# A graph layer with an expert layer on one core: W_out applied to the features, fp32 features by tile pairs, edge digits on VectorE

## The chip, the cores and the metric

The kernel runs on one core of a Trainium2 chip. The metric is the device time of one execution in microseconds (us). Engines: TensorE (PE; PEld is its weight load), VectorE (DVE), ScalarE (ACT), GpSimd (POOL) and the queue engine SyncE (SP). Each engine works through its own list in order; semaphores order them among each other.

## The reference, cut to what matters

3125 nodes with 256 features, 103,125 edges sorted by destination (each node has a loop edge). Layer norm, a graph layer with six diffusion steps, a residual, layer norm again, a top-2 router over 8 experts with two weight layers each, and a residual.

```
def _linear_diffusion(h, src, dst, k=6):            # gamma is 0
    inv_deg = 1.0 / clip(segment_sum(1, dst), 1.0)
    out = term = h
    for i in range(1, k + 1):
        term = segment_sum(term[src], dst) * inv_deg[:, None] / float(i)
        out = out + term
    return out
def _L0_gnn_ref(h, src, dst, W_in, b_in, W_out, b_out):
    x = silu(h @ W_in.T + b_in)
    x = _linear_diffusion(x, src, dst)
    return x @ W_out.T + b_out
x = x + _L0_gnn_ref(layernorm(x), ...)
x = x + _L0_ffn_ref(layernorm(x), ...)              # top-2 of 8 experts, gelu between W1 and W2
```

The diffusion acts on nodes and W_out on features, so the two commute: W_out may be applied before or after the diffusion.

## The kernel before, in words

**Tiles.** The nodes lie as 25 tiles (T) of 125 (NP); a tile is a column of the node table. The adjacency is built as dense 125 x 125 blocks in `adj`, in five groups r of 25 windows. For each window VectorE makes a one-hot comparison (`one_hots`, L1038, 125 x 2560), TensorE multiplies the one-hots of the two end points (`windows`, L1535, ten products) and ScalarE copies the counts into `adj` (`window`, L760).

**The opening** runs up to the first one-hot of group r = 1.
- VectorE compares every 25th destination with the window bounds (33 comparisons `above`, L926); TensorE counts them with 165 products of one column (L1481); VectorE turns the counts into start rows; GpSimd fetches the edges with five indirect DMAs (L587) and makes their digits: which window, which row, which column (L594 to L605, the last five an equality for the degrees, L605).
- ScalarE's queue loads W_in, b_in and x. VectorE takes W_in's largest values (the scale of an fp16 split), the layer norm statistics of the 25 tiles, and the scale; TensorE transposes W_in; ScalarE and VectorE split it into a high and a low fp16 part. Square root on ScalarE, a Newton step on VectorE.
- *Features*, tile by tile: VectorE normalises (L991), TensorE transposes (L1499, fp32), ScalarE and VectorE split the transposed tile in two fp16 parts (L733, L998), TensorE makes two bias products and six of 256 columns (L1508 to L1512), ScalarE does Silu and the high part (L742, L744), VectorE the low part (L1005), and SP writes h to DRAM.
- After all features: VectorE's last two operations on the digits (L1019, L1021), 20 key transposes (L1522), key copies (L751, L1027), the 25 one-hot windows of group 0, and the degrees (a reduction, L1071).

**The middle.** Groups 1 to 4 are mixed with the first diffusion step (L1561). Then steps 1 to 4 (L1583): for a tile, 25 products of 512 columns, ScalarE's read `t_hi`, VectorE's sum, h from DRAM, and a split for the next step.

**The last step** is a pipeline over tiles, written as one body per tile m on every engine (`last_step`; the first two and the last groups of five are unrolled). In body m, TensorE makes the 25 products of tile m (L1629), the transposes of xn2 (L1670) and logits (L1679) of older tiles, then W_out of tile m-2 (`graph_out`, L1649) and the transposes of vfin of tile m-1 (`v_T`, L1657). VectorE, in order: logits of m-10, x1 and statistics of m-3 (L1229 to L1235), at u = 2 of each five the root's Newton step (L1240 on), normalising of m-7 (L1252, L1255), low part of m-8 (L1260), a part of the expert weights (L1270), the sum of tile m (L1275) and vfin (L1283); after tile 4 the scales of the expert layer (L1183 to L1210). GpSimd adds beta to m-7 (L670), then the bias to the loaded x of m-1 (L673). ScalarE, in order: weights (L821), root (L835), high part of m-7 (L840), read of tile m (L845), copies (L850, L828), weight DMAs (L867). Products may start on tile m once VectorE has summed tile m-2. Routing, experts and the residual follow.

## Time and profile before

| | us |
|---|---|
| median of 3 runs | 1413.45 (1411.33 to 1417.82) |
| the profiled execution | 1415.04 |
| its span, first to last instruction | 1413.3 |

The rows below come from this one profiled execution. L-numbers are lines of the kernel before. In the order of time a row gives the start, the busy time of so many (x) instructions, engine, line, operation, what it writes and reads, and in brackets how long the engine had been idle and what ended it. A product's row holds its way through the pipeline, so that products in a row end sooner than their sum; spacings are taken from chain rows, which hold no overlap.

### The profile page before, as it was taken

The page shows a single profiled execution, that of the slowest core. Times are in us where ns is not written, and L with a number is a line of the kernel's source. Part 1 is how long each engine was busy: PE and PEld are TensorE (multiplying, and loading weights), DVE is VectorE, ACT ScalarE, POOL GpSimd, SP SyncE. Part 2 cuts the span into 40 slices and gives each one's busy share as a digit, 9 for nine tenths or more (in the row PEclk, how much of TensorE's full clock was granted, in tenths as well). Part 3 has the DMA queues.
Part 4 walks back from the last instruction along what each step waited for, and adds up shares of the span by engine and source line. Part 5 has one row for each costly group of instructions (what it writes and reads, how often), then busy time and mean ns, then how long its engine had stood idle before and what let it go on. Part 6 is the DMA issues. An engine that isn't in the chain of part 4 may idle for free.

```text
span 1413.3 us, 29177 instructions
## 1 busy us (share of the span) xinstructions
PE 1241.6 (88%) x8040; PEld 878.3 (62%) x8041; DVE 776.6 (55%) x1557; ACT 375.6 (27%) x743; POOL 216.5 (15%) x209
## 2 busy tenths in 40 slices
PE   7686699999999999999999999989999638998870
PEld 7465577666666666666666666556666527888760
DVE  7868899995433333333332433235566764555545
ACT  0454465653100000000000000013232323444332
POOL 1730000000000000000000000012222304566530
PEclk9865699999999999999999999999999658999995
DMA  4210001113111111101111111213333202222219
GB/s 115 64 47 11 8 23 38 30 30 93 49 36 48 34 36 44 48 25 45 44 44 30 41 45 37 38 39 106 118 98 103 75 6 67 71 71 75 71 41 269
DMA packets 66522, 81.72 MB, mean 58 GB/s; under 512 B 10746, under 2 KB 58731, under 8 KB 66335
## 3 DMA queue, kind: packets, MB, share of 16 engines
q1 hardware_dynamic: 50646, 49.82, 12.3%
q10 hardware_dynamic: 9638, 16.10, 4.1%
q0 software_dynamic: 6176, 15.01, 3.5%
q8 instruction: 35, 0.57, 0.2%
q14 instruction: 27, 0.22, 0.1%
HBM read 62.34 MB, written 19.50 MB: 58 GB/s over the span
## 4 chain that ended last, share of the span: by engine, by line
PE 67%; issue 11%; DVE 8%; DMA 5%; POOL 3%; DVEq 2%; ACT 2%; ACTq 1%; POOLq 0%; SPq 0%
PE ps L1583 38%; PE ps L1561 7%; PE ps L1535 5%; PE ps L1724 4%; PE ps L1741 4%; DVE v_b L1038 3%; PE ps L1629 2%; DMA adj<-y_dram 2%; PE ps L1481 2%; PE ps L1512 1%; POOL v_a L670 1%; POOL v_a L673 1%; DMA v_b<-xs_dram,v_a 1%; DMA h_ring<-h_dram 1%; PE ps L1709 1%
## 5 line engine op out<-in xcount | busy, mean ns | idle before, releaser
L1583 PE MATMUL ps<-v_a,adj 125*125 125x512 f16 x1375 | 297.3, 379 | 0.0
L1583 PE MATMUL ps<-v_b,adj 125*125 125x512 f16 x1250 | 270.2, 379 | 1.5 <-DVE v_b L1063 1.5
L1583 PEld LDWEIGHTS ps<-v_a,adj 125*125 (+1 forms) x1375 | 187.7, 137 | 108.9
L1583 PEld LDWEIGHTS ps<-v_b,adj 125*125 x1250 | 170.6, 137 | 100.9 <-issue 1.9
L1045 DVE SCALAR_TENSOR_TENSOR t_hi<-ps,cinv,t_hi 125x256 f32<-125x256 f32 x125 | 60.4, 483 | 284.2 <-ACT t_hi L768 284.2
L768 ACT ACTIVATE t_hi<-ps,cinv 125x256 f32<-125x256 f32 x125 | 59.2, 473 | 525.5 <-PE ps L1583 496.4
L1038 DVE TENSOR_TENSOR v_b<-v_b 125x2560 f16<-125x2560 f16 x125 | 181.0, 1488 | 8.2 <-PE ps L1535 6.6
L1629 PE MATMUL ps<-v_b,adj 125*125 125x512 f16 x625 | 146.2, 393 | 3.4 <-DVEq L1167 3.4
L760 ACT ACTIVATE adj<-ps 125x625 f32 (+1 forms) x125 | 113.4, 907 | 87.0 <-PE ps L1535 86.1
L1741 PE MATMUL ps<-adj,v_b 128*128 x672 | 113.3, 280 | 21.1 <-issue 18.8
L651 POOL MEMSET v_a<- 128x128 f32 x1 | 0.2, 205 | 827.3 <-DVEq L1167 827.3
L1535 PE MATMUL ps<-v_b 125*128 125x125 f16 x1250 | 107.2, 239 | 22.4 <-DVE v_b L1038 13.6
L1561 PE MATMUL ps<-v_a,adj 125*125 125x512 f16 x500 | 123.7, 381 | 0.0
L1535 PEld LDWEIGHTS ps<-v_b 125*128 125x128 f16 x1250 | 90.2, 107 | 50.9 <-DVE v_b L1038 24.9
L1629 PEld LDWEIGHTS ps<-v_b,adj 125*125 (+1 forms) x625 | 88.1, 142 | 53.4 <-issue 6.5
L888 ACT ACTIVATE v_b<-ps,v_a 128x128 f32<-128x128 f32 x224 | 84.2, 456 | 124.8 <-PE ps L1724 123.3
L1724 PE MATMUL ps<-v_b,adj 128*128 128x128 f16 x1344 | 116.3, 226 | 0.0
L1724 PEld LDWEIGHTS ps<-v_b,adj 128*128 x1344 | 96.2, 101 | 5.4
L1052 DVE SCALAR_TENSOR_TENSOR t_hi<-h_ring,scale,t_hi 125x256 f32<-125x256 f32 x125 | 60.6, 485 | 33.3 <-issue 18.0
L1561 PEld LDWEIGHTS ps<-v_a,adj 125*125 (+1 forms) x500 | 61.1, 136 | 25.7 <-issue 0.8
L1741 PEld LDWEIGHTS ps<-adj,v_b 128*128 128x128 f16 x672 | 56.5, 100 | 28.8 <-issue 22.5
L700 POOL DMA_INDIRECT y_dram<-adj,v_a x56 | 56.9, 1016 | 76.5 <-DVE adj L1456 63.6
(258 smaller groups left out, 1136.2 us busy)
## 6 DMA issues: line engine op xcount, KB each, us to landing
h_ring<-h_dram SPq DMA_DIRECT2D x150, 125.0 KB
w_piece<-L_ffn_W SPq DMA_DIRECT2D x64, 128.0 KB, 2.1
adj<-L_ffn_W ACTq DMA_DIRECT2D x16, 512.0 KB, 5.4
h_dram<-adj SPq DMA_DIRECT2D x25, 125.0 KB
v_a<-x SPq DMA_DIRECT2D x25, 125.0 KB
xs_dram<-v_a SPq DMA_DIRECT2D x25, 125.0 KB
adj<-x ACTq DMA_DIRECT2D x5, 560.0 KB
adj<-y_dram SPq DMA_DIRECT2D x5, 560.0 KB
```

Source lines behind the costliest of these rows:

```text
L760: a.activation(adj_w[:, row, :, bass.ds(T * i + WIN * u, WIN)].rearrange("b o q p -> b (o q) p"), cells.rearrange("b c q -> b q c"), ACT.C ...
L768: a.activation(t_hi[0:NP, :], ps[0:NP, bank, 0:D], ACT.Copy, scale=cinv[0:NP, s, bass.ds(WIN * i + u, 1)]).then_inc(S["hi_ok"], 1)
L888: last = a.activation(h_g[r][:, b * 128:(b + 1) * 128], ps[:, 2 + r, b * 128:(b + 1) * 128], ACT.Gelu, bias=b1T[:, bass.ds(e * HK + b, 1)] ...
L1038: v.tensor_tensor(one_hot_bq[RB[u]], iota_x[:, None, :, :].broadcast_to(pairs), mine[:, :, None, :].broadcast_to(pairs), ALU.is_equal).the ...
L1045: v.scalar_tensor_tensor(t_hi[0:NP, :], ps[0:NP, bank, D:2 * D], cinv[0:NP, s, bass.ds(t, 1)], t_hi[0:NP, :], ALU.mult, ALU.add).then_inc( ...
L1052: v.scalar_tensor_tensor(t_hi[0:NP, :], h_ring[0:NP, u % 2, :], scale[0:NP, 0:1], t_hi[0:NP, :], ALU.mult, ALU.add).then_inc(S["h_used"], 1)
L1535: last = te.matmul(cells[:, j * 128:j * 128 + Q], one_hot_bq[RB[u]][:, j, :, k], one_hot_bq[RB[u]][:, WIN + j, 0:Q, k], start=(k == 0), st ...
L1561: last = te.matmul(ps[0:NP, early_bank(w), :], of_tile(adj[0:NP, 0:ADJ], r - 1, w, a * NP, NP), va[:, a, :], start=(a == 0), stop=(a == T ...
L1583: last = te.matmul(ps[0:NP, u, :], of_tile(adj[0:NP, 0:ADJ], i, u, a * NP, NP), source[:, a, :], start=(a == 0), stop=(a == T - 1))
L1629: last = te.matmul(ps[0:NP, RB[u], :], of_tile(adj[0:NP, 0:ADJ], i, u, a * NP, NP), vb[:, a, :], start=(a == 0), stop=(a == T - 1))
L1724: last = te.matmul(ps[:, 2 + r, b * 128:(b + 1) * 128], w_block(part1, low, at, 128), xT16[u % XR][:, part * DK + k, :], start=(n == 0 and ...
L1741: last = te.matmul(ps[:, 4 + r, 0:D], hp[u % FR][:, b, :], w_block(part2, low, b * D, D), start=(b == 0 and n == 0), stop=(b == HK - 1 and ...
```

## The change

- **Order of the graph layer.** W_out is applied to the features at once, so the diffusion runs on silu(h W_in + b) W_out. Its transposes, products and copies leave the last step, x1 is made from vfin itself, one tile old, and the pipeline of the last step is two tiles shorter; the root moves from u = 2 to u = 0 of each five. GpSimd adds the bias to x ahead of beta, and x is loaded one body earlier.
- **Features in fp32, by pairs of tiles.** W_in and W_out are laid out transposed before the launch. There are 13 pairs (the last of one tile): T four fp32 transposes, H four fp32 products of 250 columns into [hidden, nodes], Silu with the bias by partition, F four fp32 products of 256 columns with W_out. The fp16 splits of W_in and of the transposed tiles, the bias products and the transposes of W_in go.
- **One loop over n = 0 to 15 on each engine** holds the pairs, the digits (VectorE, n = 2), the keys (n = 3 and 4) and the windows of group 0, two from n = 5 on, the last five at n = 15.
- **Digits on VectorE**, ten operations; the degrees as five equalities, a halving addition and a reduction, after the windows.
- **The count** as products of 625 columns with one weight column, 33 times, then a copy and five one-column fp32 products back to partitions. It is waited for after the first five statistics.
- h is written per pair in two parts (26 DMAs).

```diff
@@ scalar queue: loads, then the count row and the pairs
-            act.dma_start(w_raw, W_in.rearrange("(b o) k -> o b k", o=128)).then_inc(S["w_in_in"], 16)
-            act.dma_start(b_row[0:1, :], b_in[None, :]).then_inc(S["w_in_in"], 16)
+            act.dma_start(w_inT, W_inT.rearrange("(b k) o -> k b o", k=128)).then_inc(S["w_in_in"], 16)
+            act.dma_start(w_outT, W_outT.rearrange("(b o) f -> o b f", o=128)).then_inc(S["w_in_in"], 16)
...
-            a.activation(w_inH, ps[:, 7, :], ACT.Copy, scale=w_scale[:, 0:1])
-            a.activation(b_hi[0:1, :], b_row[0:1, :], ACT.Copy, scale=w_scale[0:1, 0:1]).then_inc(S["whi_ok"], 1)
+            act.wait_ge(S["count_sum"], 1)
+            a.activation(count_row[0:1, :], ps[0:1, 2:4, :].rearrange("p k c -> p (k c)")[:, 0:N // WIN], ACT.Copy).then_inc(S["count_row_ok"], 1)
...
+            def transposed(n):
+                w = PAIRS[n][1] * NP
+                act.wait_ge(S["xT_ps"], n + 1)
+                need(act, S["h_ps"], n - 1)
+                a.activation(xT[n % 2][:, :, 0:w], ps[:, 0, 0:DK * w].rearrange("k (b p) -> k b p", b=DK), ACT.Copy).then_inc(S["xT_ok"], 1)
+            def silu(n):
...
+                for b in range(DK):
+                    last = a.activation(hT[n % 2][:, b, 0:w], ps[:, 1, b * w:(b + 1) * w], ACT.Silu, bias=b_col[:, b:b + 1])
+                last.then_inc(S["silu_ok"], 1)
+            def features(n):
...
+                a.activation(h_f[n % 3][0:NP, 0:m * D], y, ACT.Copy).then_inc(S["h_act"], m)
+                a.activation(va[:, t:t + m, 0:D], y.rearrange("p (t f) -> p t f", t=m), ACT.Copy,
+                             scale=scale[0:NP, 0:1]).then_inc(S["hi_act"], 1)
@@ vector queue
-            v.scalar_tensor_tensor(w_inL, ps[:, 7, :], w_scale[:, 0:1], w_inH, ALU.mult, ALU.subtract)
...
-            def transposed(i, u):
-                n = WIN * i + u
-                dve.wait_ge(S["xT_ok"], n + 1)
-                v.tensor_tensor(xT_lo[RB[u]], ps[:, RB[u], 0:DK * 128].rearrange("k (b p) -> k b p", b=DK)[:, :, 0:NP],
-                                xT_hi[RB[u]], ALU.subtract).then_inc(S["xlo_ok"], 1)
...
+            def features(n):
+                t, m = PAIRS[n]
+                dve.wait_ge(S["hi_act"], n + 1)
+                v.scalar_tensor_tensor(va[:, t:t + m, D:2 * D], h_f[n % 3][0:NP, 0:m * D].rearrange("p (t f) -> p t f", t=m), scale[0:NP, 0:1],
+                                       va[:, t:t + m, 0:D], ALU.mult, ALU.subtract).then_inc(S["v_ready"], m)
+            def digits():
+                dve.wait_ge(S["iotas"], 2)
+                dve.wait_ge(S["gathered"], 16 * NR)
...
+                for r in range(NR):
+                    v.tensor_scalar(per_r[3][:, r, :], gd[:, r, :], win_base[0:NP, r:r + 1], -1.0, ALU.subtract, ALU.max)
+                v.tensor_scalar(per_r[0], gs, 1.0 / T, 0.5 / T - 0.5, ALU.mult, ALU.add)
+                v.drain()
+                v.tensor_scalar(e_d, e_d, float(WIN), None, ALU.min)
+                v.tensor_scalar(e_b, e_t, ROUND, ROUND, ALU.add, ALU.subtract)
+                v.drain()
+                v.scalar_tensor_tensor(per_r[2], per_r[1], -float(T), gs, ALU.mult, ALU.add)
+                v.drain()
+                v.scalar_tensor_tensor(e_k, e_d, float(T), e_a, ALU.mult, ALU.add)
+                v.drain().then_inc(S["keys_ok"], 1)
...
-            with dve.Fori(0, NB) as i:
-                for u in range(WIN):
-                    one_hots(0, i, u)
-            dve.wait_ge(S["deg_ok"], 1)
-            v.tensor_reduce(deg[0:NP, :].rearrange("p (r d) -> p r d", d=WIN), dl_eq, AX.X, ALU.add)
+            for n in range(NPAIR + 3):
+                if n < NPAIR:
+                    normalise(n)
+                if n >= 3:
+                    features(n - 3)
+                if n == DIGITS_AT:
+                    digits()
+                if n == KEYS_AT + 1:
+                    keys_b()
+                for g in first_groups(n):
+                    one_hots(0, g // WIN, g % WIN)
+            for d in range(WIN):
+                v.tensor_scalar(dl_eq[:, d, :, :].rearrange("p r s -> p (r s)"), e_d, float(d), None, ALU.is_equal)
+            v.drain()
+            half = SLOTS // 2
+            v.tensor_tensor(dl_eq[:, :, :, 0:half], dl_eq[:, :, :, 0:half], dl_eq[:, :, :, half:2 * half], ALU.add)
+            v.drain()
+            v.tensor_reduce(deg[0:NP, :].rearrange("p (r d) -> p d r", d=WIN), dl_eq[:, :, :, 0:half], AX.X, ALU.add)
@@ vector queue, last step
-                if has(3):
-                    xt = x1[:, bass.ds(m - 3, 1), :].rearrange("p a f -> p (a f)")
-                    dve.wait_ge(S["y_ps"], m - 2)
-                    dve.wait_ge(S["xb_ok"], m - 2)
-                    v.scalar_tensor_tensor(xt, ps[0:NP, 5, 0:D], scale[0:NP, 1:2], x_i[ring(3, u)], ALU.mult, ALU.add).then_inc(S["x1_ok"], 1)
+                if has(1):
+                    xt = x1[:, bass.ds(m - 1, 1), :].rearrange("p a f -> p (a f)")
+                    dve.wait_ge(S["xb_ok"], m)
+                    v.scalar_tensor_tensor(xt, vfin[ring(1, u)], scale[0:NP, 1:2], x_i[ring(1, u)], ALU.mult, ALU.add).then_inc(S["x1_ok"], 1)
...
-                if u == 2 and has(7):
+                if u == 0 and has(5):
@@ tensor queue
             for j in range(COARSE):
                 pe.wait_ge(S["above_ok"], j + 1)
-                for r in range(NR):
-                    last = te.matmul(count[:, r:r + 1], above[:, j, :].rearrange("p (g r) -> p g r", r=NR)[:, :, r],
-                                     ones16[0:NP, 0:1], start=False, stop=(j == COARSE - 1 and r == NR - 1))
+                for bank, (c0, c1) in enumerate(((0, 512), (512, N // WIN))):
+                    last = te.matmul(ps[0:1, 2 + bank, 0:c1 - c0], ones16[0:NP, 0:1], above[:, j, c0:c1], start=(j == 0), stop=(j == COARSE - 1))
+            last.then_inc(S["count_sum"], 1)
+            pe.wait_ge(S["count_row_ok"], 1)
...
-                te.matmul(bank, ones16[0:1, 128:128 + NP], b_hi[0:1, :], start=True, stop=False)
-                te.matmul(bank, ones16[0:1, 128:128 + NP], b_lo[0:1, :], start=False, stop=False)
-                for part, (xp, w) in enumerate(((xT_hi, w_inH), (xT_hi, w_inL), (xT_lo, w_inH))):
                     for b in range(DK):
-                        last = te.matmul(bank, xp[RB[u]][:, b, :], w[:, b * D:(b + 1) * D],
-                                         start=False, stop=(part == 2 and b == DK - 1))
+                        last = te.matmul(ps[:, 1, o * w:(o + 1) * w], w_inT[:, b, o * 128:(o + 1) * 128], xT[n % 2][:, b, 0:w],
+                                         start=(b == 0), stop=(b == DK - 1))
...
+            def features(n):
+                m = PAIRS[n][1]
+                pe.wait_ge(S["silu_ok"], n + 1)
+                need(pe, S["hi_act"], n)
+                for k in range(m):
+                    for b in range(DK):
+                        last = te.matmul(ps[0:NP, 6, k * D:(k + 1) * D], hT[n % 2][:, b, k * NP:(k + 1) * NP], w_outT[:, b, :],
+                                         start=(b == 0), stop=(b == DK - 1))
+                last.then_inc(S["hw_ps"], 1)
...
+            for n in range(NPAIR + 3):
+                if n < NPAIR:
+                    transposed(n)
+                if 1 <= n <= NPAIR:
+                    hidden(n - 1)
+                if 2 <= n <= NPAIR + 1:
+                    features(n - 2)
+                if n == KEYS_AT:
+                    key_transposes()
+                    pe.sem_inc(S["win_ps"], 2)
+                for g in first_groups(n):
+                    windows(0, g // WIN, g % WIN, 1 + g % 2)
...
-                def graph_out():
-                    pe.wait_ge(S["vT_ok"], m - 1)
...
-                        last = te.matmul(ps[0:NP, 5, 0:D], vT[:, b, :], w_outT[:, b, :], start=(b == 0), stop=(b == DK - 1))
...
-                def v_T():
...
-                        last = te.transpose(ps[:, 3, b * 128:b * 128 + NP], vfin[ring(1, u)][:, b * 128:(b + 1) * 128], ident2[0:NP, 0:NP])
```

`first_groups(n)` gives the windows of round n: none before n = 5, then 2(n - 5) and the next, and all that are left at n = 15. `tiles_to(n)` is min(25, 2n).

## Rows read from the trace of the kernel before

**Rows 1.** The page's chain that ended last: share of the span by line.
```profile
PE ps L1583 38%; PE ps L1561 7%; PE ps L1535 5%; PE ps L1724 4%; PE ps L1741 4%; DVE v_b L1038 3%; PE ps L1629 2%; DMA adj<-y_dram 2%; PE ps L1481 2%; PE ps L1512 1%; POOL v_a L670 1%; POOL v_a L673 1%; DMA v_b<-xs_dram,v_a 1%; DMA h_ring<-h_dram 1%; PE ps L1709 1%
```
**Rows 2.** Windows of 10 us: length, busy (count) of each engine, clock, DMA.
```profile
core 0: us, PE busy (x) PEld busy (x) DVE busy (x) ACT busy (x) POOL busy (x), PEclk, DMA share, GB/s
60.00:70.00 10.00, 5.14 (x20) 3.32 (x20) 10.00 (x7) 2.23 (x5) 9.79 (x4) 0.50 0.11 34
...
120.00:130.00 10.00, 8.27 (x70) 6.60 (x69) 9.91 (x8) 6.35 (x7) 0.00 (x0) 0.50 0.01 2
...
170.00:180.00 10.00, 10.00 (x84) 7.21 (x83) 8.05 (x8) 5.41 (x8) 0.00 (x0) 1.00 0.05 14
```
**Rows 3.** Order of time in the opening, VectorE, TensorE and GpSimd.
```profile
6.05 9.76 DVE L926 TENSOR_SCALAR adj<-adj 125x625 f16<-125x625 f16 x33
6.50 24.13 PE L1481 MATMUL ps<-adj 125*125 125x1 f16 x165 [3.71 <-DVE adj L926]
...
31.42 1.54 POOL L587 DMA_INDIRECT adj<-edges,adj  x1 [11.99 <-DVE adj L958]
...
38.18 1.57 DVE L991 TENSOR_SCALAR adj<-adj 125x256 f32<-125x256 f32 x4
...
46.17 1.32 POOL L594 TENSOR_SCALAR adj<-adj 125x1250 f32<-125x1250 int32 x1 [7.16 <-issue]
...
65.08 17.26 POOL L605 TENSOR_SCALAR adj<-adj 125x1250 f16<-125x1250 f32 x5
...
115.92 7.37 DVE L1038 TENSOR_TENSOR v_b<-v_b 125x2560 f16<-125x2560 f16 x5 [0.44 <-ACT v_b L751]
...
152.76 6.66 DVE L1071 TENSOR_REDUCE adj<-adj 125x25 f32<-125x6250 f16 x1
...
161.13 7.15 DVE L1038 TENSOR_TENSOR v_b<-v_b 125x2560 f16<-125x2560 f16 x5 [0.32 <-issue]
```
**Rows 4.** One line's instructions: min/median/max ns, first and last start.
```profile
L1005 DVE SCALAR_TENSOR_TENSOR v_a<-adj,scale,v_a x25: 470/485/3106, 43.7 to 107.8; 125x256 f32 x20, 125x256 f16<-125x256 f32 x5
```
**Rows 5.** Pieces of the chain: start, us, what (products without overlap).
```profile
180.84 0.58 PE ps L1535 x10
...
917.07 5.40 PE ps L1629 x25
...
928.08 0.86 PE ps L1649 x4
...
951.68 2.04 PE ps L1649 x4
```
**Rows 6.** Order of time, last step: two fp32 transposes, at two clocks.
```profile
953.52 0.62 PE L1657 MATMUL ps<-v_a 125*128 125x125 f32 x2
...
1030.95 0.38 PE L1657 MATMUL ps<-v_a 125*128 125x125 f32 x2
```
**Rows 7.** Order of time, last step: products of tile 15, reads by ScalarE.
```profile
1024.04 5.56 PE L1629 MATMUL ps<-v_b,adj 125*125 125x512 f16 x25
1025.24 0.45 ACT L845 ACTIVATE t_hi<-ps,cinv 125x256 f32<-125x256 f32 x1
...
1032.97 0.51 ACT L840 ACTIVATE v_a<-v_a 125x256 f16<-125x256 f32 x1 [6.74 <-POOL v_a L670]
...
1033.38 0.45 ACT L845 ACTIVATE t_hi<-ps,cinv 125x256 f32<-125x256 f32 x1
...
1042.18 0.46 ACT L845 ACTIVATE t_hi<-ps,cinv 125x256 f32<-125x256 f32 x1
...
1051.91 0.46 ACT L845 ACTIVATE t_hi<-ps,cinv 125x256 f32<-125x256 f32 x1
```
**Rows 8.** Order of time, last step: tile 5's read, weights, tile 24's read, last root.
```profile
950.92 0.47 ACT L845 ACTIVATE t_hi<-ps,cinv 125x256 f32<-125x256 f32 x1 [8.39 <-DVEq L1211]
...
962.38 1.15 ACT L821 ACTIVATE adj<-adj,v_a 128x1024 f16<-128x1024 f32 x1 [7.82 <-DMA adj<-L_ffn_W]
...
1106.98 0.46 ACT L845 ACTIVATE t_hi<-ps,cinv 125x256 f32<-125x256 f32 x1
...
1117.49 0.17 DVE L1240 TENSOR_SCALAR v_a<-v_a 125x5 f32<-125x5 f32 x1
```

More of the change, by code:

```diff
@@ L14, with gnn_ffn @@
 ROUND = 1.5 * 2.0**23
-def gnn_ffn(nc, x, src, dst, edges, W_in, b_in, W_out, b_out, gamma, beta, Wr, br, W1, b1, W2, b2, out):
+def gnn_ffn(nc, x, src, dst, edges, W_inT, b_in, W_outT, b_out, gamma, beta, Wr, br, W1, b1, W2, b2, out):
     N, D = x.shape
@@ L31, in gnn_ffn @@
     STEPS = 6
-    XS = 2.0**11
+    PAIRS = [(t, min(2, T - t)) for t in range(0, T, 2)]
+    NPAIR = len(PAIRS)
     C = WIN * SL
@@ L404, in early_bank @@
             return 6 + w % WIN % 2
-        def with_lag(eng, lag, body):
-            def group(i):
-                for u in range(WIN if i is not NB else lag):
-                    body(i, u, lambda d: not isinstance(i, int) or 0 <= WIN * i + u - d < T)
-            group(0)
-            with eng.Fori(1, NB) as i:
-                group(i)
-            group(NB)
-        def feature_tiles(eng, transposed, features):
-            def tile(i, u, has):
-                if has(0):
-                    transposed(i, u)
-                if has(2):
-                    features(i + (u - 2) // WIN, (u - 2) % WIN)
-            with_lag(eng, 2, tile)
         def loop(eng, first, end, body):
@@ L1528, in windows, with key_transposes @@
+            def key_transposes():
+                pe.wait_ge(S["keys_ok"], 1)
+                for r in range(NR):
+                    for which, keys in enumerate((e_b, e_k)):
+                        for k in range(SL):
+                            at = r * SLOTS + k * NP
+                            last = te.transpose(key_block(r, which)[:, k, 0:NP], keys[:, at:at + NP], ident_16[0:NP, 0:NP])
+                last.then_inc(S["keyT_ps"], 1)
+            def windows(r, i, u, slot=None):
                 bt = T * r + WIN * i + u
@@ L1652, in v_T @@
-                def v_T():
-                    pe.wait_ge(S["vfin_ok"], m)
-                    need(pe, S["vT_ok"], m - 1)
-                    for b in range(DK):
-                        last = te.transpose(ps[:, 3, b * 128:b * 128 + NP], vfin[ring(1, u)][:, b * 128:(b + 1) * 128], ident2[0:NP, 0:NP])
-                    last.then_inc(S["vT_ps"], 1)
-                if not has(0) and has(1):
-                    v_T()
-                if not has(0) and has(2):
-                    graph_out()
```

425 lines of the change are left out of this document (167 added, 258 removed).

## The prediction

> **What bounds the kernel now.** I read the page's chain by line first: the middle steps, which the change leaves alone, hold most of it (L1583 38%, L1561 7%); of the lines that it edits none holds over 5% [rows 1]. So the change is priced in the two stretches that it edits, the opening up to the first window group and the last diffusion step, each read in the order of time.
>
> In the opening the 10 us windows show that TensorE is the bound nowhere after 50 us: VectorE is full, TensorE is at 5 to 8 tenths, and its clock stands at 0.50 of full, 1.2 GHz, while VectorE builds one-hots alone [rows 2]. The order of time shows why [rows 3]. TensorE's 165 one-column products end at 30.6 us, though VectorE's 33 comparisons were made at 15.8; only then (31.42) can GpSimd fetch the edges, and its digits run from 46.17 to 82.3. The features start at 38.18 and last past 107, partly because VectorE loses time beside GpSimd: L1005, 485 ns at the median, takes up to 3106 ns there [rows 4]. Only after them and the keys come 25 one-hots in a row, 115.92 to 152.76, and the degrees, up to 161.13. That 161.13, the first one-hot of the next group, is what the opening delivers.
>
> In the last step TensorE looks full, but it isn't what is waited for. Tile 15's products run 1024.04 to 1029.6, yet ScalarE reads them at 1033.38: the read stands behind a copy that waits 6.74 us for a GpSimd addition, which stands behind VectorE [rows 7]. The starts of that read (L845), 1025.24, 1033.38, 1042.18 and 1051.91, lie 8.1, 8.8 and 9.7 us apart, against the 5.56 us of the tile's products and some 1.7 of smaller ones. The loop is: VectorE's sum, x1 and its statistics, normalising; GpSimd's addition; ScalarE's two reads; VectorE's sum. In some bodies ScalarE waits for expert weights too (7.82 us before 962.38) [rows 8].
>
> **The opening, step by step.** *Count.* VectorE makes a comparison every 0.296 us (9.76/33). TensorE then streams 625 columns for each. A dense stream of 512 columns costs 0.216 us at full clock (5.40/25) [rows 5], so 0.26 us or, at half, 0.53 us: the count ends between 16.3 (VectorE's pace) and 24 (6.5 + 33 x 0.53). I take 17, a half-rate start and then full rate. Behind it come one ScalarE copy of 625 numbers, five fp32 one-column products and two small VectorE operations, for which I estimate 3.5 us from neighbours of 0.2 to 0.9 us. The first fetch goes out at 20.5 instead of 31.42, and with the same 14.75 us to the digits (31.42 to 46.17) the edges are there at 35.3.
> *Normalising* starts at 38.18 now, 6.8 us after the first fetch went out. W_in's transposes and its split lie in those 6.8 us and go; the scale, the square root and the Newton step stay, by my estimate 3.4 us, behind statistics that wait a little for the count and end near 28.5. I take 32 (30.5 to 37).
> *Start of the pairs.* Two fp32 products of 256 columns take 0.86 us at full clock and 1.9 to 2.0 at half [rows 5], so H (W_in, 4 products) and F (W_out, 4) take 1.7 us each or 3.4 to 4 each, and T (4 transposes) 0.6 or 1.2. Three T, two H and one F at half clock are 14 us plus hand-overs: 33 to 47. VectorE's digits are ten operations on 1250 numbers or parts of them; the reduction of 6250 takes 6.66, so one of 1250 some 1.4, and with the shorter ones 8 us, 35.3 to 43.4, under those products and thus free. Were that cover gone, up to 8 us would be on the path; GpSimd's 36 us are gone in either case. Pair 3, two more products and the key transposes end at 52.5 at full clock, the next round at 56.5; ScalarE's two copies and its ten key copies bring the keys at 60.2; normalising, one subtraction and two one-hots end at 64.8. TensorE rests from 56.5 to 61 and I add 3 us for a clock that falls: 67.8.
> *Rounds 6 to 15.* At full clock a round is T 0.6 + H 1.7 + F 1.7 + two window groups of 0.58 + four waits of some 0.1: 5.7 us. VectorE needs 4.5 (normalising 0.8, subtraction 0.75, two one-hots of 1.474 = 36.84/25), ScalarE about as much. Seven rounds end at 107.7, the next two, without T and then without H, at 112.8 and 117.1, and the last, one subtraction and five one-hots, at 125.2. The degrees cost 9.8 us (five comparisons 2.7, a halving addition 1.9, a reduction of half of the 6.66 us one, 1.9 of small ones) where 8.4 stood. So 135 in place of 161.13: 26 us less. Bounds: at VectorE's pace 125, 36 less; at half clock throughout, see the second rival.
> *New waits.* VectorE waits for the count after five statistics; the other twenty stand behind it, and ScalarE's root behind them: that is the 30.5 to 37 above. VectorE's digits wait for the edges at n = 2; behind them stands the normalising of pair 3, which TensorE asks for at 47, so edges as late as 38 cost nothing. TensorE's key transposes wait for the digits, and T of pair 4 stands behind them: with keys at 43.4 and that point reached at 51, nothing.
> The added W_out load (256 KB) goes ahead of x on ScalarE's queue; nothing on a path waits for x now, and the last statistics read it near 25, so nothing. The 26 writes of h on SP in place of 25 have three rounds each: nothing.
>
> A rule against this: the Trainium skill (TensorE: Matmul & The Clock Gate, Part 4) says that the raised clock does not engage for transposes. The trace differs: two fp32 transposes span 0.38 us in a full-clock stretch and 0.62 in a half-clock one [rows 6]. By the rule each round would take 0.6 us more, some 6 us in all, 1386; I give that 0.05, inside the forecast's chance and range.
>
> **The last step.** It loses 50 transposes, 50 fp32 products and two ScalarE and PSUM hand-overs per tile. On TensorE that is 0.86 + 0.2 us a tile, 27 us over 25 tiles. It is not on the loop above, which keeps every one of its members: x1 is the same 0.48 us operation with another source. The square root moves from u = 2 to u = 0 of a group: 2.1 us leave the 9.7 and join the 8.1, no difference. GpSimd's x addition now stands ahead of the one on the loop; its x tile is loaded a body earlier, so I count nothing; if it lands late, the additions that follow wait and up to 1 us per tile comes back. Up to tile 4 TensorE gains 1.1 a tile, 3 us. VectorE's scales, for which ScalarE waits 8.39 us up to 950.92, then come 3 us earlier, but in the next body the loop now starts (two tiles earlier than before) and its 4 us put the read of tile 5 at 954.5 against 950.92. The expert weights, asked for at 955, are ready at 962.38 either way [rows 8]. From there both kernels go at the loop's pace, the groups of five tiles staying at some 40.5 us: about 1 us gained at tile 24. Then the end: from the read of tile 24 (1106.98) to the last square root (1117.49) are 10.5 us, two bodies of which go; 4.4 stay. What follows, up to the routing, stays. Sum of the last step: 7 us less.
>
> **Sum.** 26 + 7 = 33 us off the profiled execution's 1415.04: 1382; that execution lies 1.6 above the median of the runs, so **1380** there.
>
> **Rivals.** *The last step follows TensorE.* For it: after tile 15 its smaller products follow without a gap. Against it: the late reads [rows 7]. It would give all 27 us and the 6 at the end: 26 + 33 = 59, so 1354.
> *The clock stays low in the new rounds; this one ends slower.* For it: from 120 to 130 TensorE is 83% busy and yet at 0.50 [rows 2]; fp32 doubles its work. Against: at half clock a round is 10.3 us of TensorE, twice what the others need, so TensorE has no gaps, and where it had none (170 to 180) the clock is 1.00. The price is 4.6 us a round. With the start at half clock too, rounds 3 and 4 end at 65.6, the keys come at 69 and round 5 ends at 80; seven rounds of 10.6 end at 154, the last three at 177.5, and with the degrees the next group starts at 187: 26 us later than now, 7 back in the last step, 1432. Each such round costs 4.9 us of the 33, so it decides from about seven on. The Trainium skill (the same page, Part 1) calls the throttled state the default that activity releases, which would favour the dense stream.
> *The clock falls back in part of the rounds*, after waits such as that at 56.5 to 61: four or five rounds at half clock, 20 us: 1400.
> *VectorE's pace*: 36 + 9 us: 1368.
>
> **Chances.** The forecast 0.60, its own range 1370 to 1394; the last step by TensorE 0.12; part of the rounds at half clock 0.15; all of them 0.07; VectorE's pace 0.06. The range from 1354 to 1402 holds the forecast, VectorE's pace, the third rival and the edge of the first. A measurement here tells some 0.5% (7 us) from no change: faster by more 0.91, within 0.03, slower 0.06.
>
> **What would show it.** In the trace after: the first edge fetch near 20, keys near 44, the first one-hot near 62, rounds of 5 to 6 us with a clock of 1.00 from 68 on, the next group's first one-hot near 135; in the last step ScalarE's reads still 7 to 10 us apart, TensorE idle between tiles, and 4 to 5 us from the last read to the last square root. A round of 10 us, or reads 6 us apart, would make me wrong.

## The result, and the profile after

The changed kernel took 1376.05 us (median of 8 runs, 1372.72 to 1383.11) beside 1413.39 for the kernel before: a ratio of 0.9737, interval 0.9716 to 0.9758. In a second set of five runs (e13 below) it took 1380.61, ratio 0.976 (0.9744 to 0.9776). The profiled execution took 1378.82 with a span of 1377.1 us. The forecast was 1380.

The sum was 26 us in the opening and 7 in the last step. The traces give another split:

| part, us | before | after | difference | forecast |
|---|---|---|---|---|
| up to the next group's first one-hot | 161.13 | 123.59 | −37.5 | −26 |
| from there to ScalarE's last read of the step ahead of the last | 745.3 | 744.8 | −0.4 | 0 |
| last step, from that read to the table load behind it | 225.75 | 225.55 | −0.2 | −7 |
| the rest of the span | 281.2 | 283.1 | +2.0 | 0 |

So the total came out near the forecast because two errors of opposite sign met, 11.5 us too little in the opening and 6.8 us too much in the last step; in part that was luck. The 2.0 us in the rest of the span are not explained. Windows of 10 us of the changed kernel (length, busy time and count of each engine, clock, DMA) answer to [rows 2]:

```profile
core 0: us, PE busy (x) PEld busy (x) DVE busy (x) ACT busy (x) POOL busy (x), PEclk, DMA share, GB/s
30.00:40.00 10.00, 5.83 (x19) 4.74 (x20) 9.04 (x26) 2.78 (x4) 0.00 (x0) 0.50 0.09 32
...
60.00:70.00 10.00, 10.00 (x78) 8.90 (x78) 6.18 (x9) 6.39 (x12) 0.00 (x0) 0.95 0.10 31
70.00:80.00 10.00, 10.00 (x81) 9.02 (x80) 8.34 (x11) 7.90 (x15) 0.00 (x0) 1.00 0.16 50
...
110.00:120.00 10.00, 5.05 (x42) 3.88 (x40) 9.85 (x11) 4.55 (x5) 0.00 (x0) 0.67 0.01 2
```

From 50 us to the next group TensorE was full in one of these windows before (90 to 100, 9.99). Now it is full from 60 to 100, at a clock of 0.95 to 1.00: it looks like the bound of the rounds, which e5 tests. The order of time in the same stretch (start, duration, engine, line; in brackets the idle time before) answers to [rows 3]:

```profile
21.29 1.54 POOL L572 DMA_INDIRECT adj<-edges,adj  x1 [2.85 <-DVE adj L912]
...
32.52 2.03 DVE L945 TENSOR_SCALAR adj<-adj 125x256 f32<-125x256 f32 x6
34.46 1.39 DVE L960 TENSOR_SCALAR adj<-adj 125x250 f16<-125x250 int32 x5
...
36.10 3.55 PE L1466 MATMUL ps<-adj 128*128 128x250 f32 x8
...
40.66 1.93 PE L1466 MATMUL ps<-adj 128*128 128x250 f32 x8 [0.18 <-ACT adj L706]
...
57.62 1.10 PE L1456 MATMUL ps<-adj 125*128 125x125 f32 x4 [4.43 <-DVE adj L945]
...
58.14 2.89 DVE L986 TENSOR_TENSOR v_b<-v_b 125x2560 f16<-125x2560 f16 x2
...
64.32 0.59 PE L1456 MATMUL ps<-adj 125*128 125x125 f32 x4
...
69.36 0.59 PE L1456 MATMUL ps<-adj 125*128 125x125 f32 x4
...
107.41 7.12 DVE L986 TENSOR_TENSOR v_b<-v_b 125x2560 f16<-125x2560 f16 x5
114.45 2.06 DVE L1027 TENSOR_SCALAR adj<-adj 125x1250 f16<-125x1250 f16 x5
...
123.59 2.89 DVE L986 TENSOR_TENSOR v_b<-v_b 125x2560 f16<-125x2560 f16 x2 [0.32 <-issue]
```

The reader sees the edges' first fetch at 21.29, the digits at 34.46, right behind the normalising of the first tiles, the first hidden products at half speed (3.55) and the next already at full (1.93), a rest of 4.43 us ahead of pair 5, and rounds 5.04 us apart (64.32, 69.36).

The last step, order of time, from the trace after:

```profile
871.68 5.61 PE L1598 MATMUL ps<-v_b,adj 125*125 125x512 f16 x25 [3.45 <-DVEq L1128]
872.12 0.20 POOL L621 MEMSET v_a<- 125x125 f32 x1
877.33 0.47 ACT L813 ACTIVATE t_hi<-ps,cinv 125x256 f32<-125x256 f32 x1 [8.42 <-PE ps L1598]
880.23 0.14 POOL L622 IOTA v_a<- 125x8 f32 x1 [7.91 <-issue]
...
881.26 0.29 POOL L629 TENSOR_SCALAR_AFFINE_SELECT v_a<-v_a 125x125 f32<-125x125 f32 x1
...
881.60 35.23 PE L1598 MATMUL ps<-v_b,adj 125*125 125x512 f16 x150 [4.31 <-POOL v_a L629]
889.89 0.47 ACT L813 ACTIVATE t_hi<-ps,cinv 125x256 f32<-125x256 f32 x1 [12.09 <-PE ps L1598]
...
906.08 0.47 ACT L813 ACTIVATE t_hi<-ps,cinv 125x256 f32<-125x256 f32 x1 [4.92 <-PE ps L1598]
915.95 1.28 ACT L803 ACT_TABLE_LOAD   x1 [9.40 <-DVEq L1201]
...
921.42 0.45 ACT L813 ACTIVATE t_hi<-ps,cinv 125x256 f32<-125x256 f32 x1
```

And the same place in the trace before, the same instructions of GpSimd (L654, L655) and reads of tiles 0, 1 and 4 (L845):

```profile
910.08 0.20 POOL L654 MEMSET v_a<- 125x125 f32 x1
910.24 0.15 POOL L655 IOTA v_a<- 125x8 f32 x1
...
917.60 0.47 ACT L845 ACTIVATE t_hi<-ps,cinv 125x256 f32<-125x256 f32 x1
922.51 0.47 ACT L845 ACTIVATE t_hi<-ps,cinv 125x256 f32<-125x256 f32 x1 [4.44 <-PE ps L1629]
...
941.07 0.47 ACT L845 ACTIVATE t_hi<-ps,cinv 125x256 f32<-125x256 f32 x1 [5.02 <-PE ps L1629]
```

After the change GpSimd stands still for 7.91 us between a memset and an iota of its constants, waiting for nothing that the profile shows; before, it went on at once. TensorE waits behind tile 0 for the last of these constants, so tile 1 is read 12.56 us after tile 0. The same gap is in [rows 3]: 7.16 us ahead of the first digit operation (L594). It was there, in the opening, before. The operation that paid it is gone, and the gap now stands ahead of the next ordinary operation of GpSimd, one that is neither a memset nor a fetch; e1 tests whether it moved.

### The profile page after: what moved, and what is told of

The parts are those of the page before. It is cut to its first block, busy times and chain, and to the rows that moved or that the text cites. A ratio compares the mean times of both kernels' runs of the same rounds, so it can differ in the third digit from the quotient of the medians.

```text
span 1377.1 us, 28001 instructions
## 1 busy us (share of the span) xinstructions
PE 1192.1 (87%) x7796; PEld 834.1 (61%) x7797; DVE 745.0 (54%) x1521; ACT 364.1 (26%) x706; POOL 170.3 (12%) x193
## 4 chain that ended last, share of the span: by engine, by line
PE 67%; issue 10%; DVE 9%; DMA 6%; ACT 2%; POOL 2%; DVEq 2%; ACTq 1%; SPq 0%; POOLq 0%
PE ps L1552 39%; PE ps L1530 7%; PE ps L1658 5%; PE ps L1675 4%; PE ps L1498 4%; DVE v_b L986 3%; PE ps L1598 2%; PE ps L1466 2%; DMA adj<-y_dram 2%; PE ps L1477 1%; DMA adj<-L_ffn_W 1%; DMA v_b<-xs_dram,v_a 1%; DMA h_ring<-h_dram 1%; POOL v_a L640 1%; PE ps L1643 1%
## 5 line engine op out<-in xcount | busy, mean ns | idle before, releaser
L1552 PE MATMUL ps<-v_b,adj 125*125 125x512 f16 x1250 | 270.2, 379 | 1.9 <-DVE v_b L1011 1.9
L1598 PE MATMUL ps<-v_b,adj 125*125 125x512 f16 x625 | 153.7, 409 | 8.7 <-POOL v_a L629 4.3
L1498 PE MATMUL ps<-v_b 125*128 125x125 f16 x1250 | 96.2, 225 | 16.6 <-issue 9.4
L1498 PEld LDWEIGHTS ps<-v_b 125*128 125x128 f16 x1250 | 83.2, 100 | 42.0 <-DVE v_b L986 16.0
L661 POOL DMA_INDIRECT v_b<-xs_dram,v_a x56 | 60.7, 1084 | 49.0 <-DVEq L1369 32.2
```

Of the source, the lines that this page charges most:

```text
L661: g.indirect_dma_start(x_g[u], None, xs_dram, bass.IndirectOffsetOnAxis(ap=idx_g[:, j:j + 1], axis=0)).then_inc(g_in[u], 16)
L1498: last = te.matmul(cells[:, j * 128:j * 128 + Q], one_hot_bq[RB[u]][:, j, :, k], one_hot_bq[RB[u]][:, WIN + j, 0:Q, k], start=(k == 0), st ...
L1552: last = te.matmul(ps[0:NP, u, :], of_tile(adj[0:NP, 0:ADJ], i, u, a * NP, NP), source[:, a, :], start=(a == 0), stop=(a == T - 1))
L1598: last = te.matmul(ps[0:NP, RB[u], :], of_tile(adj[0:NP, 0:ADJ], i, u, a * NP, NP), vb[:, a, :], start=(a == 0), stop=(a == T - 1))
```

## The experiments

For each run the table has, from its trace: the next group's first one-hot; of the last step the time from the last read of the step before to the read of tile 4, from there to tile 5, from tile 5 to tile 24, and from tile 24 to the table load that follows; their sum; and the time and ratio over all runs.

| run | next group | to 4 | 4 to 5 | 5 to 24 | end | last step | us | ratio (interval) |
|---|---|---|---|---|---|---|---|---|
| before | 161.13 | 34.68 | 9.85 | 156.06 | 25.16 | 225.75 | 1413.39 | 1 |
| after | 123.59 | 37.65 | 15.34 | 154.29 | 18.27 | 225.55 | 1376.05 | 0.9737 (0.9716–0.9758) |
| e1 | 124.09 | 33.44 | 15.55 | 151.83 | 18.26 | 219.08 | 1373.13 | 0.9715 (0.9693–0.9738) |
| e2 | 125.34 | 33.13 | 15.49 | 152.92 | 18.27 | 219.81 | 1373.68 | 0.971 (0.9683–0.9736) |
| e3 | 123.91 | 37.99 | 15.33 | 152.31 | 18.78 | 224.41 | 1377.1 | 0.9754 (0.973–0.9777) |
| e4 | 134.40 | 37.91 | 15.33 | 152.97 | 18.27 | 224.48 | 1386.37 | 0.9812 (0.979–0.9834) |
| e5 | 142.66 | 37.69 | 15.32 | 153.88 | 18.28 | 225.17 | 1395.79 | 0.988 (0.9864–0.9895) |
| e6 | 146.93 | 33.22 | 15.09 | 154.11 | 18.25 | 220.67 | 1393.95 | 0.9854 (0.9837–0.9871) |
| e7 | 123.25 | 35.91 | 15.47 | 153.03 | 18.26 | 222.67 | 1375.63 | 0.9738 (0.9717–0.9758) |
| e9 | 123.89 | 32.17 | 8.03 | 157.38 | 22.93 | 220.51 | 1374.92 | 0.973 (0.9717–0.9743) |
| e10 | 124.62 | 35.55 | 9.74 | 151.72 | 18.78 | 215.79 | 1371.74 | 0.9708 (0.9695–0.9722) |
| e11 | 123.67 | 30.48 | 15.61 | 146.86 | 18.27 | 211.22 | 1367.55 | 0.9667 (0.9652–0.9683) |
| e12 | 124.49 | 35.81 | 11.62 | 147.35 | 18.29 | 213.07 | 1367.61 | 0.9676 (0.9661–0.9691) |
| e13 | 123.41 | 34.95 | 15.32 | 153.62 | 18.28 | 222.17 | 1380.61 | 0.976 (0.9744–0.9776) |

**e1 and e13: the gap moved.**

```
-            g.iota(iota_x, [[1, 128], [0, SL]], ...).then_inc(S["iotas"], 1)
             pool.wait_ge(S["bound_ok"], 1)
             g.partition_all_reduce(w_all3, w_abs, ...)
             ...                                       # five edge fetches
+            g.iota(iota_x, [[1, 128], [0, SL]], ...).then_inc(S["iotas"], 1)
```

> The changed kernel with one GpSimd operation moved: the iota that makes the 125x256 comparison table now stands behind the five edge fetches instead of ahead of the partition reduction. Theory A: behind every partition reduction GpSimd pays once, 7 to 8.5 us, ahead of its next ordinary operation; before, the digits paid it in the opening (7.16 us ahead of L594), after the change nothing ordinary is left there and the constants of the last step pay it (7.91 us between 872.1 and 880.2), with TensorE waiting for them. Then the gap moves to the opening (near 29 to 37 us, where nothing waits for GpSimd), the constants are made within 1.5 us, tile 1 of the last step is read some 7 us earlier against tile 0, and the kernel takes 1369 (ratio 0.969 to the kernel before). Theory B: the gap belongs to the place of these instructions in the program, after 840 us without work; it stays where it is, and the time stays at 1376 (0.974).

VectorE also waits for the moved iota ahead of its key copies. GpSimd in the trace of e1, last fetch, moved iota, and the constants of the last step:

```profile
28.07 1.21 POOL L570 DMA_INDIRECT adj<-edges,adj  x1 [0.30 <-issue]
36.91 1.52 POOL L573 IOTA v_b<- 125x256 f16 x1 [7.63 <-issue]
...
875.24 0.20 POOL L621 MEMSET v_a<- 125x125 f32 x1
875.40 0.14 POOL L622 IOTA v_a<- 125x8 f32 x1
```

The mechanism of theory A is shown: the gap, 7.63 us, stands ahead of the moved iota, where nothing waits for GpSimd, and the constants run through. Tile 1 is read 5.39 us after tile 0 instead of 12.56. That the gap hangs on the partition reduction and not on the fetches behind it, the trace after shows at a second place, where no fetch lies between:

```profile
908.83 0.48 POOL L645 PARTITION_ALL_REDUCE v_a<-v_a  x1
917.83 0.63 POOL L637 TENSOR_TENSOR v_a<-v_a 125x256 f32<-125x256 f32 x1 [8.52 <-issue]
```

The Trainium skill (GPSIMD Engine Reference, section 2.1, Instruction dispatch) says that the first call into freshly loaded GpSimd code pays a load of some 6 us that no instruction in the profile stands for; the gaps here fit that and are longer, 7.0 to 9.8 us. That code is what is loaded in them no run shows directly.

The price that theory A put on the gap was too high: 1369 was expected, 1373.13 came. Up to tile 4, where the gap lies, the last step is 4.2 us shorter than in the trace after; another 2.3 lie behind tile 5, where the runs with the gap differ by nearly as much among each other (152.31 to 154.29). The median fell by 2.9, with overlapping intervals. e13 is the control.

> The changed kernel once more, as it is, beside the three others. It should take 1376 again (0.9737 to the kernel before), with the gap of 8 us on GpSimd ahead of the constants and 3 to 4 us less than the others if theory A of e1 holds for them: that is, e1's 1373.1 against 1376.05 was a gain of the moved iota and not of the day.

It took 1380.61, more than expected. The four runs with the gap whose opening ends as in the changed kernel (after, e3, e7, e13) have ratios of 0.9737 to 0.976, mean 0.9747; e1 and e2 have 0.971 and 0.9715. That is 5 us of 1413, and single pairs of them can't be told apart. The traces agree: with the gap ahead of the constants (after, e3, e4, e5, e7, e13) the last step takes 224.1 us in the mean (222.17 to 225.55), with gap or wait moved and nothing else changed in that step (e1, e2, e6) 219.9 (219.08 to 220.67). So the gap costs some 4 us.

**e2: the wait moved instead of the gap.**

```
-                if isinstance(i, int) and m == 0:
+                if isinstance(i, int) and m == 6:
                     pe.wait_ge(S["pool_const"], 1)
```

> The changed kernel with TensorE's wait for GpSimd's constants moved from behind tile 0 of the last step to tile 6, where the first of them is used. The gap on GpSimd stays. If this wait is what took back the 7 us forecast for the last step, tiles 1 to 4 are read some 7 us earlier and the kernel takes about 1369 (0.969). Rival: the expert weights and the loop of VectorE, GpSimd and ScalarE set the pace, so that an earlier start is waited away by tile 7; then 1374 to 1376.

The gap stays (8.80 us in its trace) and tile 4 is read as early as in e1: 33.13 us against 37.65, 4.5 us sooner instead of the 7 expected. So it is this wait by which the gap reached the path, and the weights did not absorb it: 219.81 for the last step. The time, 1373.68, lies nearer to the rival's 1374 to 1376 than to 1369, since the gap's price was taken too high here too.

**e3: TensorE loaded again in the last step.**

```
+                if has(0) and has(7):
+                    ...  # two fp32 products 128x256, two fp32 transposes of constants
             last_step(pe, body)
```

> The changed kernel with the removed work of TensorE put back as a load that nobody reads: for each of tiles 7 to 24 of the last step two fp32 products of 256 columns and two fp32 transposes of constants. Forecast's theory (TensorE is off the path of the last step): no change, 1376, at most 1 us more. Rival (the last step follows TensorE): 18 tiles by 0.86 to 1.06 us, 16 to 19 us more, 1392 to 1395.

No change, as expected: 152.31 us from tile 5 to tile 24 against 154.29, and 1377.1. The main products ran a little faster with the load, and as fast as before the change. Their line, first of the trace before, then after, then of e3 (busy us, mean ns of one, idle time before):

```profile
L1629 PE MATMUL ps<-v_b,adj 125*125 125x512 f16 x625 | 146.2, 393 | 3.4 <-DVEq L1167 3.4
```

```profile
L1598 PE MATMUL ps<-v_b,adj 125*125 125x512 f16 x625 | 153.7, 409 | 8.7 <-POOL v_a L629 4.3 <-DVEq L1128 3.4 <-DVE t_hi L1235 0.8
```

```profile
L1598 PE MATMUL ps<-v_b,adj 125*125 125x512 f16 x625 | 145.3, 393 | 9.3 <-POOL v_a L629 5.1 <-DVEq L1128 3.4 <-DVE t_hi L1235 0.7
```

The granted clock goes with it: in windows of 30 to 40 us of the last step it is 0.91 to 0.96 before (945 to 1105), 0.87 to 0.91 after and 0.91 to 1.00 in e3 (both 920 to 1070). The removed work had kept the clock up. Without it the main products took some 8 us longer in all, and the time is the same.

**e4: the count as it was.**

```
-                    last = te.matmul(ps[0:1, 2 + bank, 0:c1 - c0], ones16[0:NP, 0:1], above[:, j, c0:c1], ...)
+                for r in range(NR):
+                    last = te.matmul(count[:, r:r + 1], above[:, j, :]...[:, :, r], ones16[0:NP, 0:1], ...)
```

> The changed kernel with the count made the old way, 165 products of one column each, and nothing else undone. The first edge fetch then goes out near 31.5 instead of 21.3. Theory A: the edges stand on the path, since VectorE's digits stand ahead of the normalising of pair 3: digits end near 51, the key transposes move from 48 to about 57, and the kernel takes 7 to 11 us more, 1383 to 1387. Theory B: the products of pairs 0 to 2 hide the digits, which had 7 us of slack (40.9 against 48.0); then 3 us more or less, 1376 to 1379.

10.3 us more: the size that theory A expected, but by another path. GpSimd's first fetch in e4, and VectorE's normalising and digits:

```profile
31.71 1.54 POOL L573 DMA_INDIRECT adj<-edges,adj  x1 [13.42 <-DVE adj L911]
```

```profile
42.94 2.03 DVE L944 TENSOR_SCALAR adj<-adj 125x256 f32<-125x256 f32 x6
44.88 1.39 DVE L959 TENSOR_SCALAR adj<-adj 125x250 f16<-125x250 int32 x5
```

The normalising itself starts 10.42 us later (42.94 against 32.52), as much as the fetch: 20 of the 25 statistics stand behind VectorE's wait for the count. From there on the opening is the same, shifted. The count's path to the end runs through the statistics; the digits only follow. Statistics ahead of that wait would take them off it. That was not tried, so what the later edges alone would cost, with 7 us of slack against 10.4, is not shown.

**e5: window groups behind the pairs.**

```
-            end = T if n == NPAIR + 2 else min(T, 2 * (n - FIRST_AT) + 2)
-            return range(max(0, 2 * (n - FIRST_AT)), end)
+            return range(T) if n == NPAIR + 2 else range(0)
```

> The changed kernel with all 25 window groups of the opening behind the last pair instead of two in each round. Theory A (TensorE sets the pace of the rounds, so the one-hots among them are nearly free): the rounds get about 0.9 us shorter each, ten of them 9 to 10 us, but 20 more one-hots of 1.47 us stand in a row behind them, 29 us: the next group's first one-hot comes 16 to 20 us later than 123.6, the kernel takes 1392 to 1396. Theory B (VectorE sets the pace of the rounds): what the rounds lose is given back one for one, and the time stays within 5 us of 1376.

TensorE and VectorE in e5: two transposes a round apart, and the 25 one-hots:

```profile
64.30 0.59 PE L1455 MATMUL ps<-adj 125*128 125x125 f32 x4
...
68.16 0.59 PE L1455 MATMUL ps<-adj 125*128 125x125 f32 x4
```

```profile
98.33 35.26 DVE L985 TENSOR_TENSOR v_b<-v_b 125x2560 f16<-125x2560 f16 x25
```

Rounds of 3.86 us instead of 5.04, then 35 us of one-hots: the next group comes 19.1 us later. Theory A: two one-hots, 2.9 us of VectorE, make a round only 1.18 us longer, and half of the opening's gain comes from placing them there.

**e6: the digits on GpSimd.** Here the product of a digit with 25 is held in 16 bits, so some of the keys, and with them the result, differ.

```
-                if n == DIGITS_AT:
-                    digits()
+            pool.wait_ge(S["gathered"], 16 * NR)
+            ...  # 14 operations on GpSimd
```

> The changed kernel with the edge digits on GpSimd again, in 14 operations in place of VectorE's 10. GpSimd starts when its gap behind the partition reduction is over, near 37, and needs 26 to 36 us (the 36 of before as a bound): keys at 63 to 73 instead of 40.9, and the key transposes 15 to 25 us later than 48.0. Theory A (the edge chain is the path of the opening; the gap of GpSimd is then paid in the opening and no more in the last step): opening 15 to 27 us longer, last step 6 to 7 shorter, 1384 to 1396 in all. Theory B (the pairs hide the digits): opening as now, last step 6 to 7 shorter, 1370.

In e6, the first and the last of GpSimd's digit operations, and TensorE's key transposes:

```profile
37.12 5.65 POOL L580 TENSOR_SCALAR adj<-adj 125x250 f16<-125x250 int32 x5 [7.82 <-issue]
...
66.04 2.27 POOL L592 TENSOR_TENSOR adj<-adj 125x1250 f16<-125x1250 f16 x1
```

```profile
68.36 2.39 PE L1487 MATMUL ps<-adj 125*125 125x125 f16 x20 [19.68 <-POOL adj L592]
```

The key transposes, at 48.01 in the changed kernel, wait until 68.36, and the next group starts 23.3 us later. The gap is ahead of the digits again, and the last step 4.9 us shorter than in the trace after, of the 6 to 7 expected. Theory A, with both of its halves.

**e7: key copies one round later.**

```
-                if n == KEYS_AT + 1:
+                if n == FIRST_AT:
                     keys_b()
```

> The changed kernel with VectorE's copies of the transposed keys one round later, behind the normalising of pair 5 instead of ahead of it. In the changed kernel TensorE rests from 53 to 57.6, since pair 5 is normalised only at 56.8, behind those copies, which wait for ScalarE's; its clock falls meanwhile. Theory A: with pair 5 ready at 53 TensorE works on through, the first rounds keep their clock, and the next group starts 3 to 6 us earlier: 1370 to 1373. Theory B: the first one-hots (58) are what counts, and they don't move: no change, 1376.

TensorE in e7, the last products of round 5, the first window groups and the products of the next pair:

```profile
56.15 1.89 PE L1477 MATMUL ps<-adj 128*125 128x256 f32 x8
60.23 0.76 PE L1498 MATMUL ps<-v_b 125*128 125x125 f16 x10 [2.19 <-DVE v_b L986]
...
63.10 3.20 PE L1466 MATMUL ps<-adj 128*128 128x250 f32 x8
```

Theory B. TensorE works on to 58, rests there for the first one-hots, and its products run slow afterwards (3.20 instead of 1.86) all the same. The rest moved; 123.25 against 123.59.

**e9: the old spacing of the last step**, on e1.

```
-                if u == 0 and has(5):
+                if u == 2 and has(7):
                     ...  # root; the stages behind it two tiles later, on every engine
```

> The kernel of e1 with the stages of the last step as far apart as before the change: the square root for five tiles at the third tile of a group instead of the first, normalising seven tiles behind the products instead of five, and two bodies more at the end. By the prediction's step (the root's place is neutral, two bodies at the end cost 6): 6 us more than e1, 1379. Theory from the trace after: with the root at the first tile the read of tile 5 waits 15.4 us, for the scales, the root and the normalising in one chain, where before it waited 9.9; then the old spacing gives 5 us there and loses 6 to 7 at the end: 1373 to 1375.

Tile 5 is read 8.03 us after tile 4 instead of 15.55, and the end takes 22.93 instead of 18.27. But the loop between takes 5.5 us more (157.38): 220.51 in all, 1.4 more than e1. The time, 1374.92, is what the theory from the trace after said (1373 to 1375), not what the prediction's step gives (1379). The edit takes back the whole spacing and not the root alone: a pipeline two tiles shorter saves 4.7 us at the end and, with what tile 5 and the loop do, 1.4 in the sum.

**e10: the scales earlier**, on e1.

```
-                if isinstance(i, int) and m == WIN - 1:
+                if isinstance(i, int) and m == 1:
                     scales()
```

> The kernel of e1, and VectorE's scales of the expert weights (30 short operations, 6.3 us) with GpSimd's two reductions for them worked out behind tile 1 of the last step instead of behind tile 4. Theory A: from tile 1 to 4 TensorE is the bound and VectorE is mostly idle, while behind tile 4 the scales stand in one chain with x1, the root and the normalising, for which the read of tile 5 waits 15.5 us; then that wait gets 5 to 6 us shorter and the kernel takes 1367 to 1368. Theory B: what comes behind tile 5 (the expert weights) absorbs it: 1372 to 1373, as e1.

The wait of tile 5 shrank by 5.8 us, as theory A has it, but tile 4 was read 2.1 later (3.4 counted from tile 0), since VectorE's work on tile 2 now stands behind the scales: last step −3.3, median −1.4, within the interval of e1. The 1371.74 lie nearer to theory B's 1372 to 1373 than to A's 1367 to 1368, but not by B's cause: from tile 5 to tile 24 nothing changed (151.72 against 151.83).

**e11: the expert weights asked for earlier**, on e1.

```
+                if u in (0, 2, 3) and has_unit(i, 1):     # at the start of the body
+                    ...  act.dma_start(w_raw32(...), weights)
                 ...  # weights' high part, root, copy, read of the tile
-                if u in (0, 2, 3) and has_unit(i, 1):
-                    ...  act.dma_start(w_raw32(...), weights)
```

> The kernel of e1, and ScalarE asks for the expert weights at the start of the bodies u = 0, 2 and 3 of the last step instead of at their end, 1 to 5 us earlier, so that they are there in the next body. Theory A (the loop of VectorE, GpSimd and ScalarE sets the pace, as the prediction has it): ScalarE's waits for weights shrink, those for GpSimd grow, five tiles still take some 40.5 us, the kernel 1371 to 1373. Theory B (the weights set the pace: ScalarE waits for them 67.6 us in the last step, against 60.2 before the change): five tiles take 36 to 38 us, the kernel 1360 to 1365.

ScalarE's high parts of the weights and its copies for the tables, by line, in the trace after and in e11 (after the second bar the idle time before them):

```profile
L797 ACT ACTIVATE adj<-adj,v_a (+1 forms) x16 | 18.3, 1146 | 67.6 <-DMA adj<-L_ffn_W 67.6
...
L808 ACT ACTIVATE v_a<-v_a 125x256 f16<-125x256 f32 x25 | 12.6, 503 | 46.1 <-POOL v_a L640 45.1 <-DMA xs_dram<-v_a 1.0
```

```profile
L813 ACT ACTIVATE adj<-adj,v_a (+1 forms) x16 | 18.4, 1147 | 3.5 <-issue 3.0
...
L824 ACT ACTIVATE v_a<-v_a 125x256 f16<-125x256 f32 x25 | 12.7, 508 | 102.7 <-POOL v_a L640 101.6 <-DMA xs_dram<-v_a 1.0
```

64 us of waiting for weights went, and 56.6 came back as waiting for GpSimd's addition. Reads of tiles 10, 15 and 20 stand at 952.91, 993.45 and 1034.29, 40.5 and 40.8 apart (e1: 41.8 and 41.6), so five tiles go at the loop's pace, as theory A has it, and the waits for weights had cost some 1 us in five tiles; only the four tiles behind the last root gained more (27.3 us against 31.7). That is 5.0 us from tile 5 to 24, and a ratio of 0.9667, whose interval lies below e1's and the change's: this one is faster than both kernels. Its 1367.55 lies between the two theories' ranges (1371 to 1373, 1360 to 1365). Of the 7.9 us by which its last step is shorter than e1's, 3.0 lie ahead of tile 4, which the edit doesn't touch (see what is left open).

**e12: e10 and e11 together.**

> The kernels of e10 and e11 in one: the iota behind the fetches, the scales behind tile 1, the weights asked for at the start of the bodies. If the gains add up: by theory A of e10 and theory A of e11 some 1366, by theory A of e10 and theory B of e11 1354 to 1360; by theory B of both it stays at 1372.

1367.61, near the 1366 expected from the two theories A, but the sum behind that is not what happened: the scales add nothing to e11.

## Why the prediction came out, and where its steps failed

*Opening, 26 forecast, 37.5 measured: the mechanism held, the size of the term was off.* It is past even the 36 that the prediction gave as a bound at VectorE's pace. Count (17.4 for 17), first fetch (21.29 for 20.5) and normalising (32.52 for 32) were right. Mis-sized were: the products of pairs 0 to 2, taken at half clock throughout, which are at full from 40.66, so F of pair 0 ends at 44.3 instead of 47; the hand-overs up to the second one-hot (16.7 us instead of 17.8); and the 3 us added there for the clock. That cost is real (57.62 and 58.51 run at half speed), but it falls on TensorE while VectorE makes those one-hots (58.14 to 61.03): together 6.8 us. The rounds took 5.04 instead of 5.7, after a first one of 7.2, which gives 2.5 (the round's own terms add up to 5.56, not 5.7, which is 1.0 of it); the last rounds and the degrees (9.1 for 9.8) another 2. TensorE as the bound of the new rounds was right (e5). So was the cover of the digits: they end at 40.93 and the key transposes start at 48.01. That TensorE was the bound nowhere after 50 us before the change was misread: it was full from 90 to 100. No term of the sum rests on that.

The step on new waits said that the statistics stand behind the count; e4 shows that a later count reaches the end by them, at its full price of 10.4 us.

*Clock.* The rivals with a low clock didn't come: 0.95 to 1.00 from 60 to 100, after one rest. The rule that I weighed from the Trainium skill (TensorE: Matmul & The Clock Gate, Part 4), by which 1386 would have come, is not borne out here either: the four transposes of a pair take 0.59 us in the full-clock rounds and 1.07 at the start.

*Last step, 7 forecast, 0.2 measured (3.6 in the trace of e13).* TensorE off the path was right (e3: the load put back costs nothing; the first rival, 1354, falls). The end was right: 6.9 us less for the 6 forecast. The step that failed is "GpSimd's 36 us are gone in either case". I counted the removed digits as nothing but relief, with the 7.16 us of [rows 3] inside the 14.75 from fetch to digits, and didn't ask who pays them next. They went to the constants of the last step, behind which TensorE waits; e1, e2 and e6, which take gap or wait off the path, have a last step some 4 us shorter than the six runs with it. The rest of what was missing lies in tiles 5 to 24, where the runs differ among each other without a cause shown. With the gap gone (e1) the prediction's items come out close, each counted from the last read of the step before and against the kernel before: tile 4 is read 1.2 us sooner (3 forecast), tile 5 4.5 later (3.6), tile 24 0.2 later (1 sooner), and the table load comes 6.7 sooner (7). With it (after) these are 3.0 later, 8.5 later, 6.7 later and 0.2 sooner.

"The square root moves ...: no difference" was not tested by itself: e9 takes back the whole spacing. And the loop as pace-setter held under e11's test, with a correction: in three bodies of five ScalarE in fact waits for expert weights, [rows 8] had such a wait, and the end of the stage, where no root follows, is faster without it. That the removed work kept TensorE's clock up (e3) the prediction didn't have; off the path it cost nothing.

*Left open:* with the same rest of 3.45 us ahead of it, tile 0 of the last step is read 8.9 us after the step before in after, e3 and e11 and 11.6 to 11.9 in e1, e2, e4 and e13, TensorE's products being slower there. The granted clock shows where: in e13 it is 0.67 from 870 to 880, on tile 0, and 1.00 from 880 to 890; in the trace after it is 1.00 from 870 to 880 and 0.66 from 880 to 890, on tile 1; in e11 it is 1.00 from 865 to 895. Why the clock falls at one tile, at the other or at neither no run shows. It is 3 us of the difference between e1 and e11, and it covers part of the gap where both occur (e13: 18.8 us to tile 1, after: 21.5).

## What to carry to other kernels

When work is taken off an engine, look for what its first instruction paid, an idle time ahead of it that waits for nothing in the profile: it isn't removed with the work but passes to the next instruction that needs the same thing, and the price depends on who waits there. Place a cheap operation where nobody waits, to pay it. And where a wait is taken away inside a loop (weights in e11, tile 5 in e9), read which wait ends next before counting it: 56.6 of 64 us came back.

## What the runs showed of the hardware

In all fourteen traces GpSimd stands still ahead of the first iota or arithmetic operation behind a partition reduction, in the opening or at the constants and again in the last step: 7.0 to 9.8 us with nothing to wait for (the one of 6.9 in the last step before ends with a DMA). Four memsets between run without it (after, e2, e4). A load on TensorE that nobody needs can be free and even make the needed products quicker, 393 ns against 409 (e3), at a higher granted clock. The clock column alone can mislead: in e4 it reads 1.00 in a window in which the eight products of the first pair take as long as in the trace after at 0.50. The trace of e4 holds no clock record ahead of 51.8 us, and the column reads full where it has none. First the products by the order of time, then their window in e4:

```profile
46.52 3.55 PE L1463 MATMUL ps<-adj 128*128 128x250 f32 x8
```

```profile
40.00:50.00 10.00, 5.41 (x17) 4.34 (x18) 8.89 (x28) 2.68 (x4) 0.00 (x0) 1.00 0.11 38
```
